# Projecting q and k of a head pair with one set of weight columns, in two attention layers of a four-layer model

## The edit

The weight columns stand once: a piece is 512 tokens of q or k for both heads, 64 rows each, and a batch has four such pieces and two of v (fourth layer: two of q). ScalarE writes the high halves straight to their places, in two instructions of 64 rows; VectorE takes the low halves from the PSUM bank, with the bias, and for k also copies the high half to the other 64 rows. The bank is free after VectorE's part. The lower operand of k has zeros in the other head's rows. Ahead of the first turn the pieces of the first batch go to six banks (fourth layer: two), and x is split into high and low in four parts. The unit slots carry three pieces each (fourth layer: one). The small lists that later mixture layers use are prepared inside the first mixture layer instead of behind it.

```diff
-            NW = 2 if shared else 4
-            N_BIAS = 0 if shared else 4
+            NW = 1 if shared else 2
+            N_BIAS = 0 if shared else 2
...
-            slots = ((0, 0), (1, 0)) if shared else ((0, 0), (1, 0), (1, 1), (2, 0), (2, 1), (3, 0))
-            NS = 1 if shared else 2
+            pieces = [("q", 0), ("q", 1)] + ([] if shared else [("k", 0), ("k", 1), ("v", 0), ("v", 1)])
+            NP, NQ = len(pieces), sum(x != "v" for x, _ in pieces)
+            slots = ({(0, 0): 0}, {(0, 0): 1}) if shared else ({(0, 0): 0, (1, 1): 1, (3, 0): 2},
+                                                              {(0, 0): 3, (1, 1): 4, (3, 0): 5})
+            first_banks = [m(0), m(1)] if shared else [x[:, c * CH:(c + 1) * CH] for x in (s0, s1, ot) for c in range(2)]
...
+            def group_at(t, u):
+                return (t, 1) if u < 2 else (t + 1, 0)
+            def freed(eng, t, b, idx):
                 if idx == 0:
+                    t, b, idx = (t, 0, NP) if b else (t - 1, 1, NP)
...
+                if pieces[idx - 1][0] == "v":
+                    wait(eng, v_copied, t, b * (NP - NQ) + idx - NQ)
                 else:
-                    wait(eng, qk_copied, t, before(u, "qk") + sum(x != "v" for x, _ in pieces[u][:idx]))
+                    wait(eng, stacked, t, b * NQ + idx)
...
-                        w = slice((h + (2 if x == "k" else 0)) * P, (h + (2 if x == "k" else 0) + 1) * P)
-                        nc.tensor.matmul(piece_bank, w_hi[:, w], x_hi[:, cols], start=True, stop=False)
-                        nc.tensor.matmul(piece_bank, w_hi[:, w], x_lo[:, cols], start=False, stop=False)
-                        ins = nc.tensor.matmul(piece_bank, w_lo[:, w], x_hi[:, cols], start=False, stop=True)
+                        w = slice(0, P) if x == "q" else slice(P, 2 * P)
+                        nc.tensor.matmul(bank, w_hi[:, w], x_hi[:, cols], start=True, stop=False)
+                        nc.tensor.matmul(bank, w_hi[:, w], x_lo[:, cols], start=False, stop=False)
+                        ins = nc.tensor.matmul(bank, w_lo[:, w], x_hi[:, cols], start=False, stop=True)
                     ins.then_inc(projected.sem, 1)
 
                 def score(turn, u, k):
                     if k == 0:
-                        pe.wait_ge(stacked.sem, stacked.here(turn, (u + 1) * NS))
+                        pe.wait_ge(stacked.sem, stacked.here(turn, (u // 2 + 1) * NQ))
...
-                pe.wait_ge(x_split, 1)
-                for u in range(2):
-                    for idx in range(len(pieces[u])):
-                        piece(0, u, idx)
+                for idx, bank in enumerate(first_banks):
+                    pe.wait_ge(x_split, pieces[idx][1] + 1)
+                    piece(0, 0, idx, bank)
+                pe.wait_ge(x_split, B * T // CH)
...
-                    dst = raw[x][:, c * CH:(c + 1) * CH]
+                    act.wait_ge(projected.sem, projected.here(t, b * NP + idx + 1))
+                    for h in range(2):
+                        rows, cols = slice(h * DK, (h + 1) * DK), slice(c * CH, (c + 1) * CH)
+                        dst = q_rows[rows, 2 * b + h, cols] if x == "q" else k_high[h][rows, b, cols]
+                        if shared:
+                            ins = nc.scalar.copy(dst, bank[rows, :])
+                        else:
+                            ins = nc.scalar.activation(dst, bank[rows, :], ACT.Identity,
+                                                       bias=bias[rows, (x == "k"):(x == "k") + 1])
                     ins.then_inc(qk_copied.sem, 1)
...
+                def take_rest(t, b, idx, bank=piece_bank):
+                    x, c = pieces[idx]
+                    if x == "v":
+                        add_bias(t, b, idx, bank)
+                        return
+                    dve.wait_ge(qk_copied.sem, qk_copied.here(t, b * NQ + idx + 1))
+                    cols = slice(c * CH, (c + 1) * CH)
+                    for h in range(2):
+                        rows, other = slice(h * DK, (h + 1) * DK), slice((1 - h) * DK, (2 - h) * DK)
+                        u = 2 * b + h
+                        if x == "q":
+                            high, low = q_rows[rows, u, cols], q_rows[other, u, cols]
+                        else:
+                            high, low = k_high[h][rows, b, cols], k_low[rows, u, cols]
+                            nc.vector.tensor_copy(k_high[h][other, b, cols], high)
+                        if shared:
+                            ins = nc.vector.tensor_tensor(low, bank[rows, :], high.bitcast(F32), ALU.subtract)
+                        else:
+                            ins = nc.vector.scalar_tensor_tensor(low, bank[rows, :], bias[rows, (x == "k"):(x == "k") + 1],
+                                                                 high.bitcast(F32), ALU.add, ALU.subtract)
                     ins.then_inc(stacked.sem, 1)
...
                             for x in range(2):
-                                if project and (j, x) in slots[:len(pieces[later[1]])]:
-                                    add_bias(*later, slots.index((j, x)))
                                 add_up(turn, u, 2 * j + x)
-                            if j == 1 and project:
-                                split(*later, "q")
+                                if project and (j, x) in slots[u % 2]:
+                                    take_rest(*group_at(turn, u), slots[u % 2][j, x])
...
                 split_w(0)
+                for c in range(B * T // CH):
+                    tokens = slice(c * CH, (c + 1) * CH)
+                    dve.wait_ge(ch_ready, src_turned - B * T // CH + c + 1)
+                    dve_step.done(dve, split_high(x_hi[:, tokens], src[:, tokens]))
+                    split_low(x_lo[:, tokens], src[:, tokens], x_hi[:, tokens]).then_inc(x_split, 1)
+                    if c == 1 and shared:
+                        for b in range(B):
+                            dve.wait_ge(kv_copied, 2 * b + 1)
+                            ins = split_k(2 * b, raw["qk"[b]])
+                        dve_step.done(dve, ins)
+                    if c == 1:
+                        for idx, bank in enumerate(first_banks):
+                            take_rest(0, 0, idx, bank)
+                dve_step.done(dve, start_res(dve))
```

More of the change, by code:

```diff
@@ L169, in program @@
         earlier_e = sb("earlier_e", [P, E * E])
+        list_work = sb("list_work", [P, 2 * E])
         row_no = sb("row_no", [P, 3])
@@ L948, in attention_64_direct @@
             w_hi, w_lo = [over(f"{name}d_w_{x}", "big_b", y, [P, NW * P]) for x, y in (("hi", 520), ("lo", 1032))]
-            bias = big_b[:, 1544:1548]
+            bias = big_b[:, 1544:1546]
             v_bias = big_b[:, 2 * T:3 * T]
@@ L962, in attention_64_direct @@
             GROUPS = ((0, 1, 2), (3, 4, 5), (6, 7))
-            qk = [("q", 0), ("q", 1)] + ([] if shared else [("k", 0), ("k", 1)])
-            pieces = [qk + ([("v", 0), ("v", 1)] if u % 2 == 0 and not shared else []) for u in range(UNITS)]
-            slots = ((0, 0), (1, 0)) if shared else ((0, 0), (1, 0), (1, 1), (2, 0), (2, 1), (3, 0))
-            NS = 1 if shared else 2
-            def before(u, kinds):
-                return sum(x in kinds for p in pieces[:u] for x, _ in p)
+            pieces = [("q", 0), ("q", 1)] + ([] if shared else [("k", 0), ("k", 1), ("v", 0), ("v", 1)])
[3 more added lines that the diff above has]
+            first_banks = [m(0), m(1)] if shared else [x[:, c * CH:(c + 1) * CH] for x in (s0, s1, ot) for c in range(2)]
             stage_loaded, w_loaded = sem(name + "d_stage_loaded"), sem(name + "d_w_loaded")
@@ L976, in attention_64_direct @@
             w_ready = going_on("direct_w_ready", PAIRS, 1)
[L977 to L980, removed]
+            projected = going_on("attention_projected", PAIRS, B * NP)
+            qk_copied = going_on("attention_qk_copied", PAIRS, B * NQ)
+            v_copied = going_on("attention_v_copied", PAIRS, B * (NP - NQ) or 1)
+            stacked = going_on("attention_stacked", PAIRS, B * NQ)
             scored = going_on("attention_scored", PAIRS, UNITS * TB)
@@ L988, in attention_64_direct @@
             n_before, src_turned = count["norm"], count["turned"]
-            def freed(eng, t, u, idx):
+            def group_at(t, u):
+                return (t, 1) if u < 2 else (t + 1, 0)
+            def freed(eng, t, b, idx):
                 if idx == 0:
-                    t, u = unit_at(t, u, -1)
-                    idx = len(pieces[u])
+                    t, b, idx = (t, 0, NP) if b else (t - 1, 1, NP)
                 if isinstance(t, int) and t < 0:
                     return
-                if pieces[u][idx - 1][0] == "v":
-                    wait(eng, v_copied, t, before(u, "v") + sum(x == "v" for x, _ in pieces[u][:idx]))
+                if pieces[idx - 1][0] == "v":
+                    wait(eng, v_copied, t, b * (NP - NQ) + idx - NQ)
                 else:
```

(112 more changed lines are left out.)

25 lines of the change are left out of this document (removed).

## What the kernel has to compute

```python
# second layer
q = (x @ Wq + bq).reshape(b, n, h, dk).transpose(0, 2, 1, 3)
k = (x @ Wk + bk).reshape(b, n, h, dk).transpose(0, 2, 1, 3)
v = (x @ Wv + bv).reshape(b, n, h, dv).transpose(0, 2, 1, 3)
scores = jnp.einsum('bhqd,bhkd->bhqk', q / jnp.sqrt(jnp.float32(dk)), k)
attn = jax.nn.softmax(jnp.where(allowed, scores, -jnp.inf), axis=-1)
out = jnp.einsum('bhqk,bhkd->bhqd', attn, v)
return out.transpose(0, 2, 1, 3).reshape(b, n, h * dv) @ Wo
# fourth layer
q = (xn @ Wq).reshape(b, n, HEADS, DIM_HEAD).transpose(0, 2, 1, 3) * SCALE
k, v = (kv[..., :DIM_HEAD], kv[..., DIM_HEAD:])      # kv = xn @ Wkv
attn = jax.nn.softmax(jnp.einsum('bhid,bjd->bhij', q, k), axis=-1)
```

## The kernel as it stood

| what | of before |
|---|---|
| profiled execution: its time, its span | 2424.81 us, 2422.8 us |
| TensorE, VectorE, ScalarE busy in the span | 2046.8, 1450.4, 1242.4 us |
| second layer, 840 to 880 us: TensorE, VectorE, ScalarE busy; granted clock | 39.98, 28.42, 21.95 us; 1.00 |
| second layer, 600 to 640 us: the same | 23.00, 18.69, 10.41 us; 0.54 |
| fourth layer, 1960 to 2000 us: the same | 40.00, 25.89, 22.31 us; 1.00 |
| fourth layer: pieces, first one, first score | 32, 1819.53 us, 1827.26 us |
| list preparation on VectorE behind the first mixture layer | 592.60 to 595.16 us |

### One profiled run, no edit

The page is one execution under the profiler, slowest core; times in us unless marked ns, Lnnn a source line. Parts: engine busy times, 40 slices in busy tenths (PEclk is TensorE's granted clock), DMA queues, the critical chain, the costliest instruction groups (busy, mean ns, idle before and its releaser), DMA issues.

```text
span 2422.8 us, 33641 instructions
## 1 busy us (share of the span) xinstructions
PE 2046.8 (84%) x10879; PEld 1204.4 (50%) x10879; DVE 1450.4 (60%) x3265; ACT 1242.4 (51%) x1870; POOL 204.0 (8%) x209
## 2 busy tenths in 40 slices
PE   6999999836799999999839999848929999946794
PEld 2555555535466666666422222247815555525573
DVE  3777777533567777667575433153476666667565
ACT  3556555412356555555439999723325555534342
POOL 0000000023000000000000000035400000002532
PEclk9999999958799999999969999958959999967897
DMA  9200000032000000000000000023110000001311
GB/s 217 1 1 1 1 0 0 1 119 79 5 5 5 4 4 4 1 3 0 3 8 1 1 1 0 2 86 92 46 40 5 1 3 0 1 30 63 89 41 50
DMA packets 75310, 61.44 MB, mean 25 GB/s; under 512 B 21664, under 2 KB 65968, under 8 KB 74800
## 3 DMA queue, kind: packets, MB, share of 16 engines
q1 hardware_dynamic: 69040, 47.06, 7.9%
q0 software_dynamic: 6144, 12.76, 1.6%
HBM read 37.33 MB, written 22.47 MB: 25 GB/s over the span
## 4 chain that ended last, share of the span: by engine, by line
PE 69%; issue 11%; DVE 8%; POOL 6%; ACT 4%; DMA 1%; SPq 0%; DVEq 0%; ACTq 0%; POOLq 0%
PE ot L1105 12%; PE s L1081 6%; PE s L1083 6%; PE s L680 5%; PE ot L691 5%; PE mm L1118 4%; PE ot L2855 4%; PE s L2880 4%; PE mm L648 4%; POOL f_rows L2033 3%; POOL sp_outs L2040 2%; PE mm L1069 2%; PE mm L1071 2%; PE mm L1070 2%; PE mm L1064 2%
## 5 line engine op out<-in xcount | busy, mean ns | idle before, releaser
L1195 ACT ACTIVATE probs<-s,zeros 128x1024 f32<-128x1024 f32 (+4 forms) x384 | 346.7, 919 | 312.4 <-PE s L1083 187.2
L1264 DVE TENSOR_TENSOR big_c<-big_c,probs 128x1024 f32<-128x1024 f32 (+4 forms) x288 | 258.2, 896 | 86.5 <-ACT probs L1195 79.4
L1105 PE MATMUL ot<-probs,big_c 128*64 128x512 f32 (+2 forms) x1280 | 303.0, 576 | 0.0
L2933 ACT ACTIVATE probs<-s,zeros 128x1024 f32<-128x1024 f32 x256 | 267.3, 1112 | 34.2 <-PE s L2880 32.6
L680 PE MATMUL s<-q_ch,k_ch 128*128 128x512 f32 (+3 forms) x384 | 155.2, 504 | 0.0
L1081 PE MATMUL s<-a1d_q_rows,a1d_k_high 128*128 128x512 f32 (+3 forms) x384 | 155.2, 404 | 0.0
L785 ACT ACTIVATE probs<-s,zeros,half 128x1024 f32<-128x1024 f32 (+7 forms) x128 | 106.6, 833 | 88.8 <-PE s L680 79.7
L2880 PE MATMUL s<-q_ch,k_ch 64*128 64x512 bf16 x512 | 142.5, 386 | 8.7 <-ACT probs L2933 6.5
L691 PE MATMUL ot<-probs 128*128 128x512 f32 (+3 forms) x384 | 148.6, 496 | 0.1
L1083 PE MATMUL s<-a1d_q_rows,a1d_k_low 128*128 128x512 f32 (+3 forms) x384 | 142.0, 370 | 0.0
L1118 PEld LDWEIGHTS mm<-out_w,o_ch 128*128 128x128 f32 x768 | 99.5, 192 | 85.4 <-issue 64.4
(11 more groups left out here) (350 smaller groups left out, 3913.4 us busy)
## 6 DMA issues: line engine op xcount, KB each, us to landing
f_w_raw<-in_f_w SPq DMA_DIRECT2D x16, 512.0 KB, 6.9
f_rows<-zero_row SPq DMA_DIRECT2D x4, 1518.0 KB, 15.2
f_rows_in<-f_rows SPq DMA_DIRECT2D x12, 396.0 KB, 5.0
f_raw<-in_f_w SPq DMA_DIRECT2D x8, 514.0 KB, 7.7
f_rows_in<-f_rows SPq DMA_DIRECT2D x8, 330.0 KB, 5.8
big_b<-in_a_dup SPq DMA_DIRECT2D x8, 258.0 KB, 2.6
nrm<-sp_outs SPq DMA_DIRECT2D x4, 512.0 KB, 4.9
nrm_ch<-sp_outs SPq DMA_DIRECT2D x4, 512.0 KB, 4.7
```

Source lines behind the costliest of these rows:

```text
L1105: ins = nc.tensor.matmul(ot[odd * DK:(odd + 1) * DK, a:z], v[:, b, k, h, :], probs[:, k % RING, a:z], start=(j == 0), stop=(k == last_key( ...
L1195: nc.scalar.activation(probs[:, k % RING, low:T], s[x][:, low:T], ACT.Exp, bias=zeros[:], scale=scale).then_inc(exp_done.sem, 1)
L1264: nc.vector.tensor_tensor(part, part, probs[:, k % RING, low_of(k):T], ALU.add).then_inc(summed.sem, 1)
L2933: nc.scalar.activation(probs[:, (k % 2) * G2 + h, :], s[i % 2][:], ACT.Exp, bias=zeros[:], scale=D2 ** -0.5).then_inc(exp_done.sem, 1)
```

## Timing with the edit

Change in run time: -1.8%.

The changed kernel took 2381.34 us (median of 4 runs, 2379.27 to 2383.11) against 2424.56 us for the kernel before on the same chip: 43 us less, ratio 0.9824 (95% interval 0.9809 to 0.9838). The profiled execution took 2383.11 us, its span is 2381.0 us.

What follows compares the result with a forecast made beforehand. TensorE was taken to set the time, busy 39.98 of every 40 us in the second layer's steady part. Gains of 41, 10, 14, 2.5 and 2.6 us, together 70, less 11 given back, made 2364 us, 60 less, between 2345 and 2387.

Steps and rivals of the forecast that it cites:

- TensorE is the limit in both layers: Steady second and fourth layer: half the q and k pieces go at 0.69 us each, saving 41 us and 10 us.
- The first score of the second layer comes 14 us earlier: Start of the second layer: six banks and a split by quarters bring the first score to about 623.5 us.
- The fourth layer's start: Start of the fourth layer: it still waits for k and v, so a gain of only 2.5 us.
- the removal of the list work from the path: Preparation of the small lists, taken off the path: 2.6 us saved.
- 11 us are given back: Even unit's last slot to odd unit's first: 3.2 us against a chain of about 3.9, 0.7 us lost in 16 units.
- No other hand-over waits: Other slots between pieces: most lie 4 us apart, so no further loss was counted.
- VectorE and ScalarE have room: Second layer's steady part: VectorE busy about 28 and ScalarE about 22 of 40 us, totals staying about as they were.
- The strongest case for a slower kernel: ScalarE-VectorE chain late at nearly every piece: 0.75 us at some 104 steady pieces costs 78 us, giving 2432 us; slower 0.03.

## Review

### Why the prediction was right about the direction and missed part of the size

The kernel went from 2424.56 to 2381.34 us. Two causes made the gain: half of the q and k matmuls are gone from a TensorE that sets the pace, and the first pieces of the second layer no longer queue for one PSUM bank. (A piece is 512 tokens of q, k or v projected into one bank; a unit is one head of one batch, and a turn does a head pair in four units.) A third fact held the gain at 43 us: of the 41.7 us that the removed matmuls freed in the second layer's turns, 28.7 came back, some 25 of them as waits of TensorE for VectorE. The forecast was 60 us, 2364 us with a range of 2345 to 2387.

- *TensorE is the limit in both layers, so a removed matmul is removed time, at 0.23 us each.* Right between the waits. In the fourth layer the turns gained 9.5 us for a forecast of 10. With the three matmuls of each piece issued twice, all else as after the change, the kernel took 2433.47 us, 52 us more than 2381.34; the second layer's turns took 37.6 us of that, for 60 pieces that would be 41.7 us at full price, and the fourth layer's 9.6.
- *The first score of the second layer comes 14 us earlier.* Right: 13.1 us, counted from the first transpose. With the six first pieces back in one bank alone the kernel took 2392.13 us and the first score came 28.45 us after the first piece, not 14.52. The fourth layer's start gained 4.2 us for 2.5; the removal of the list work from the path gave its 2.6.
- *11 us are given back, 0.7 us at the short gap between the last piece of an even unit and the first of the next, because a bank is now free only after VectorE's part.* This is the step that failed. The place and the mechanism were right, the size was not: the gap between the pieces is 2.83 us, counted as 3.2, and the chain through ScalarE and VectorE 4.05 us, counted as 3.9; the difference of 1.23 us at 15 places makes 18 us. Within the chain ScalarE's two halves took the 1.38 us they were given. VectorE's four operations were given 2.1 us, though at the 0.69 us each that the forecast names they would be 2.8; they took 2.39.
- *No other hand-over waits.* This was taken for granted ("most slots lie 4 us apart") and is the other part of the miss. The sum looked at who waits for a piece's bank, and not at what stands behind the piece in VectorE's program. There the accumulation that frees the output projection's bank stands behind the piece's low parts, and the next group of the projection starts 0.44 us late (2.31 us after the start of the product ahead of it instead of 1.87) 14 times, 6 us. With only these two changed round on VectorE the waits at the projection disappeared, a turn of the second layer went from 69.40 to 68.50 us, and the kernel took 2371.04 us.
- *VectorE and ScalarE have room.* Right, and it is why the loss is one of order: they were busy 1447.5 and 1249.5 us after the change, 1450.4 and 1242.4 before. With the pieces in the order q, k, v, q, k, v, so that a k piece stands ahead of the accumulation in every unit and a v piece at the short gap, the wait at the gap fell from 16.6 to 0 us, but the projection's rose from 5.2 to 36.0 us, and the kernel took 2397.56 us. With the same order of pieces and the accumulation ahead of the low parts both went, a turn took 66.50 us and the kernel 2358.38 us, ratio 0.9734 to before: the forecast gain and a little more, from the same instructions.

Together 28.7 us came back where 11 were forecast, and this difference of 18 us is the miss: the gain was 43 us and not 60. Two parts stay open. Of the 28.7 us some 4 are in neither of the two waits. And without waits a turn would be 65.66 us by the count of matmuls; the best run is 0.8 us above that, with next to no waits left, and no run shows where they go.

The strongest case for a slower kernel, a wait of 0.75 us at each of 104 pieces, was refuted: TensorE waits ahead of 15 pieces, 16.6 us in all, and added matmuls cost nearly their full time.

VectorE does its work in program order in these rows: in the run with the order q, k, v, q, k, v alone the accumulation starts at 863.17 us, 0.02 us after the last low part ends, though the projection's group that it reads had started at 859.15 us and took 0.83 us. The Trainium skill, page "TensorE: Matmul & The Clock Gate", in the table at its head, calls the queues of ScalarE and VectorE strictly first in, first out; for VectorE the trace agrees with this, with the 36.0 us above. The Trainium skill, page "Perfetto Trace Analysis", section "Optimizing Scalar/DVE Operations", says that where such engines aren't full but make bubbles on others, breaking up instructions may let work end sooner. The trace shows such bubbles, with VectorE busy 29.38 of 40 us; no run here broke an instruction up, and turning round two whole groups was enough.

### What to carry to other kernels

When the release of a buffer moves to another engine, list what stands behind that work in the engine's program and which waits of the critical engine hang on it; an engine that is 73% busy can still hold up everything behind one early wait. For a bank that is handed through two engines, compare the chain with the shortest gap between two uses, and put the piece with the shortest hold there. Change the two together: here the other order of pieces alone cost 16 us, VectorE's order alone gained 10, and the two together gained 23.

### What the runs showed of the hardware that was not expected

- Half the rows cost as much as all: ScalarE's copy with bias took 682 ns for 64x512 and 687 ns for 128x512; VectorE's subtraction of an SBUF operand from PSUM took 689 ns for 64x512 (the fourth layer's low parts), its addition 684 ns for 128x512 (the second layer's v). A piece of both heads, which ScalarE writes in two instructions of 64 rows, thus costs it as much as two pieces.
- Matmuls of 512 columns with a weight load each follow one another at 0.23 us at the full granted clock (starts at 850.94, 851.16 and 851.40 us in the kernel before). The Trainium skill, page "TensorE: Matmul & The Clock Gate", section "Back-to-back issue gap", has about 131 ns sustained and 216 ns for the isolated one; these rows lie nearer to the second, and the measurement decides.
- Stages with unchanged code moved by 2.4 and 3.2 us between the two profiled executions, in opposite directions, so differences below some 3 us in such a stretch are not to be told from chance by one trace. The same unchanged code between the second and the fourth layer took 605 us in one of the later runs and 613 us after the change.
